# Seven products of halved blocks in place of eight in a down projection

**Profiler page.** One profiled execution on the slowest core, in us unless ns is written; L12 is line 12 of the kernel. 1 busy time (PEld: TensorE's weight loads), 2 busy tenths in 40 slices (PEclk: granted clock), 3 DMA queues, 4 the chain that ended last, 5 costly groups with the idle time before them and its releaser, 6 DMA issues.

```text
span 2493.3 us, 36991 instructions; the slowest of 8 cores (2472.5 to 2493.3 us)
## 1 busy us (share of the span) xinstructions
PE 2390.5 (96%) x11072; PEld 1081.8 (43%) x11072; DVE 1227.1 (49%) x2195; ACT 822.9 (33%) x1334; POOL 205.5 (8%) x168
## 2 busy tenths in 40 slices
PE   5789999789999999999999999999999999999998
PEld 2334434334444444444444444444444444444454
DVE  6867665566433664346633655326543466333212
ACT  5354153141221614234241523216142252413041
POOL 1210210121010001100011001100011000110010
PEclk9999999899999999999999999999999999999999
DMA  9999678999755645565546645556455655455453
GB/s 181 255 223 226 160 186 194 190 221 224 233 171 193 191 137 183 177 205 173 170 139 205 210 148 173 170 188 197 143 169 167 204 194 163 151 161 178 136 177 127
DMA packets 203720, 454.72 MB, mean 182 GB/s; under 512 B 98128, under 2 KB 98128, under 8 KB 203536
## 3 DMA queue, kind: packets, MB, share of 16 engines
q1 hardware_dynamic: 189136, 399.93, 50.8%
q0 software_dynamic: 14400, 52.44, 13.4%
HBM read 422.94 MB, written 60.82 MB: 194 GB/s over the span
## 4 chain that ended last, share of the span: by engine, by line
PE 78%; DMA 9%; DVE 5%; SPq 3%; issue 2%; ACT 2%; POOL 0%; DVEq 0%; ACTq 0%; POOLq 0%
PE ps L551 33%; PE ps L510 26%; PE ps L453 4%; PE ps L435 4%; PE ps L428 4%; PE ps L470 4%; PE ps L391 3%; SPq L1365 2%; DMA wF<-wo 1%; DMA s_fr<-wF 1%; DMA wF<-wfk 1%; PE ps L569 1%; DVE bsA L831 1%; DMA TC<-z 1%; DMA TA<-z 1%
## 5 line engine op out<-in xcount | busy, mean ns | idle before, releaser
L551 PE MATMUL ps<-wF,hid 128*128 128x512 bf16 x4096 | 919.7, 380 | 11.9 <-DMA wF<-wfv 10.3
L551 PEld LDWEIGHTS ps<-wF,hid 128*128 128x128 bf16 x4096 | 400.8, 98 | 499.0 <-issue 19.0
L510 PE MATMUL ps<-TB,wF 128*128 128x512 bf16 x2048 | 457.4, 382 | 17.3 <-DMA wF<-wfk 8.9
L510 PE MATMUL ps<-TC,wF 128*128 128x512 bf16 x1984 | 446.2, 381 | 4.3 <-ACT hid L798 3.7
L510 PEld LDWEIGHTS ps<-TB,wF 128*128 128x128 bf16 x2048 | 200.8, 98 | 264.5 <-issue 28.0
L510 PEld LDWEIGHTS ps<-TC,wF 128*128 128x128 bf16 x1984 | 194.6, 98 | 241.5 <-issue 11.7
L800 ACT ACTIVATE hid<-ps,vec 128x512 bf16<-128x512 f32 x256 | 175.4, 690 | 340.6 <-PE ps L510 340.4
L1112 DVE SCALAR_TENSOR_TENSOR acc<-acc,ps 128x512 f32<-128x512 f32 x64 | 43.7, 687 | 358.1 <-PE ps L551 358.1
L798 ACT ACTIVATE hid<-ps 128x512 bf16<-128x512 f32 x256 | 151.8, 594 | 190.1 <-PE ps L510 188.9
L1269 POOL TENSOR_TENSOR acc<-acc,b2q 128x1024 f32<-128x1024 f32 x32 | 75.5, 2358 | 1377.3 <-ACT acc L769 1377.3
L1165 DVE TENSOR_TENSOR hid<-hid 128x512 bf16<-128x512 bf16 x256 | 108.2, 428 | 110.9 <-ACT hid L798 110.8
(11 more groups left out here) (120 smaller groups left out, 1856.8 us busy)
## 6 DMA issues: line engine op xcount, KB each, us to landing
wF<-s_w SPq DMA_DIRECT2D x224, 512.0 KB, 3.9
wF<-s_fk SPq DMA_DIRECT2D x112, 512.0 KB, 5.0
wF<-s_fv SPq DMA_DIRECT2D x96, 512.0 KB, 3.5
wA<-s_kv SPq DMA_DIRECT2D x56, 512.0 KB, 4.5
x<-xcore SPq DMA_DIRECT2D x32, 512.0 KB, 7.4
wF<-wfv POOLq DMA_DIRECT2D x32, 512.0 KB, 9.1
wF<-q POOLq DMA_DIRECT2D x32, 512.0 KB, 10.8
s_w<-wF SPq DMA_DIRECT2D x32, 512.0 KB, 8.8
```

The costliest lines, as they stand in the source:

```text
L510: ins = pe.matmul(up_bank(pos, m)[:], tile[:, o:o + 128], src[:, 512 * k:512 * (k + 1)], start=(i == 0), stop=(i == KT - 1))
L551: ins = pe.matmul(ps[j][:], hid[:, 512 * m + 128 * j:512 * m + 128 * (j + 1)], tile[:, 512 * u:512 * (u + 1)], start=(m == 0), stop=(m == 31))
```

**Old kernel.**

| | before |
|---|---|
| time, median of 3 | 2493.55 us (2492.72 to 2875.41) |
| profiled execution, span of its slowest core | 2493.3 us (slowest of 2472.5 to 2493.3) |
| TensorE matmul busy | 2390.5 us (96%), 11072 matmuls |
| VectorE busy | 1227.1 us (49%) |
| ScalarE busy | 822.9 us (33%) |
| GpSimd busy | 205.5 us (8%) |
| chain that ended last: share of TensorE, of DMA, of VectorE | 78%, 9%, 5% |
| granted TensorE clock, mean of each core | 0.986 to 0.993 |
| DMA | 454.72 MB, mean 182 GB/s |

**Computes.**

```
yn = layernorm(x)
kk = square(relu((0.5*yn + 0.5*shift(yn)) @ Wfk))      # 1024 -> 4096
rr = sigmoid(yn @ Wfr)                                 # 1024 -> 1024
x  = x + rr * (kk @ Wfv)                               # 4096 -> 1024: the first FFN's down projection
x  = layernorm(x_in + x)
y  = silu(layernorm(x) @ w1 + b1)                      # second FFN, dequantized weights
x  = layernorm(x + x + 0.5 * (y @ w2 + b2))
```

**Patch.** For blocks 2 to 7 the first FFN's down projection is computed by the Strassen-Winograd identity on two-by-two blocks: tokens are split in halves (`later`: tokens 256 to 511), the hidden dimension by the second pair of each four slices, and the outputs in halves. Seven products of 32 matmuls each (256 tokens, half of the hidden slices, 512 outputs) take the place of eight. The sums of quarters of `hid` are made by VectorE in place (`combine`), one of them in `TC`. The four sums of weight blocks (T1 to T4) are made once, by VectorE, during stage (1, 1), and kept in HBM; GpSimd's queue loads the blocks and stores the sums. Banks 0 and 1 and banks 2 and 3 hold two sums that go on accumulating from product to product; copies of them on the way are kept in `TB` (`keep_product`, `complete`), and four quarters of the output are gated from there or from PSUM (`gated`). Each product reads its own four weight tiles, 28 a stage where there were 16. The output is the reference's; the order of the sums is another.

```diff
+def seven(pos):
+    b, w = STAGES[pos]
+    return w == 0 and b >= 2
+
+
+DOWN_TILES = [28 if seven(pos) else 16 for pos in range(len(STAGES))]
+FBASE = [FPRE + sum(16 + DOWN_TILES[i] for i in range(pos)) for pos in range(len(STAGES) + 1)]
+FALL = FBASE[-1]
+QBASE = [sum(21 if seven(i) else 14 for i in range(pos)) for pos in range(len(STAGES))]
+PLACE = [(pos, t) for pos in range(len(STAGES)) for t in range(16 + DOWN_TILES[pos])]
+PRODUCTS = ((0, 0, 0), (2, 1, 0), (0, 0, 0), (2, 0, 1), (0, 2, 0), (2, 1, 0), (0, 1, 1))
+PRODUCT_B = ("B11", "B21", "T2", "T1", "T3", "B22", "T4")
...
+FRESH = (0, 1, 3)
...
+        def pieces(s):
+            if s % 3 == 0:
+                return [mr[:, 1024 * i:1024 * (i + 1)] for i in range(4)]
+            of = (ek[0], ek[1], ek[2], bb[0]) if s % 3 == 1 else (bb[1], bb[2], um[0], um[1])
+            return [t[:].bitcast(BF16) for t in of]
...
+        hq = hid[:].rearrange("p (q k a t) -> p q k a t", q=8, k=2, a=2)
+        sq3 = TC[:].rearrange("p (q a t) -> p q a t", q=8, a=2)
+
+        def quarter(g, k, t):
+            return hq[:, 2 * g:2 * g + 2, k, :, 256 * t:256 * (t + 1)]
+
+        def part(i):
+            return TB[:].bitcast(F32)[:, 512 * i:512 * (i + 1)]
...
+            def product(pos, ph, j, u):
+                b = STAGES[pos][0]
+                tile = weights(pos, 16 + 4 * ph + u)
+                bank, which, later = PRODUCTS[ph]
+                if u == 0 and ph == 0:
+                    pe.wait_ge(a_up, 32 * pos + 28 + j + 1)
+                elif u == 0 and ph == 1:
+                    pe.wait_ge(a_up, 32 * pos + 30 + j + 1)
+                elif u == 0 and ph == 2:
+                    pe.wait_ge(v_s, 16 * (b - 2) + 12)
+                    pe.wait_ge(a_pt, 6 * (b - 2) + 2)
+                elif u == 0 and ph == 3:
+                    pe.wait_ge(v_d, 8 * b + 2)
+                elif u == 0 and ph == 4:
+                    pe.wait_ge(a_pt, 6 * (b - 2) + 4)
+                elif u == 0 and ph == 5:
+                    pe.wait_ge(v_s, 16 * (b - 2) + 16)
+                    pe.wait_ge(a_pt, 6 * (b - 2) + 6)
+                elif u == 0:
+                    pe.wait_ge(v_d, 8 * b + 4)
+                if ph == 0:
+                    pe.wait_ge(v_sq, 32 * b + 8 * u + 6)
+                elif ph == 1:
+                    pe.wait_ge(v_sq, 32 * b + 8 * u + 8)
+                for cb in range(4):
+                    q, a = 2 * u + cb // 2, cb % 2
+                    o = 512 * (4 * q + 2 * (which % 2) + a) + 256 * later + 128 * j
+                    of = hid[:, o:o + 128]
+                    if which == 2:
+                        o = 512 * q + 256 * a + 128 * j
+                        of = TC[:, o:o + 128]
+                    ins = pe.matmul(ps[bank + j][:], of, tile[:, 512 * cb:512 * (cb + 1)],
+                                    start=(ph in FRESH and u == 0 and cb == 0),
+                                    stop=(u == 3 and cb == 3), skip_group_check=ph not in FRESH)
+                return ins
+
+            def products(pos, n):
+                ph, second = divmod(n, 2)
+                if ph < 6:
+                    for u in (2 * second, 2 * second + 1):
+                        product(pos, ph, 0, u)
+                        product(pos, ph, 1, u).then_inc(p_dn if u == 3 else p_q, 1)
+                    return
+                for u in range(4):
+                    ins = product(pos, ph, second, u)
+                    if u == 3:
+                        ins.then_inc(p_dn, 1)
+                    elif second:
+                        ins.then_inc(p_q, 1)
...
+                if seven(pos):
+                    for n in range(14):
+                        products(pos, n)
+                        rows.to(pos, 32 + n + 2 * (n // 13))
+                    rows.to(pos, 48)
+                    continue
...
+            def keep_product(pos, ph, i):
+                b = STAGES[pos][0]
+                act.wait_ge(p_dn, 8 * pos + ph + 1)
+                if ph == 3:
+                    act.wait_ge(v_pt, 6 * (b - 2) + 2)
+                for j in range(2):
+                    act.activation(out=part(i + j), in_=ps[PRODUCTS[ph][0] + j][:],
+                                   func=AF.Identity).then_inc(a_pt, 1)
...
+            def combine(b, g, step):
+                n = 16 * (b - 2)
+                if step == 0:
+                    if g == 0:
+                        ve.wait_ge(p_up, 32 * POS[b - 1, 1] + 32)
+                    ve.wait_ge(v_sq, 32 * b + 8 * g + 8)
+                    s3 = sq3[:, 2 * g:2 * g + 2]
+                    ve.tensor_tensor(out=s3, in0=quarter(g, 0, 0), in1=quarter(g, 0, 1),
+                                     op=OP.subtract).then_inc(v_s, 1)
+                    ve.tensor_tensor(out=quarter(g, 0, 1), in0=quarter(g, 0, 1),
+                                     in1=quarter(g, 1, 1), op=OP.add).then_inc(v_s, 1)
+                elif step == 1:
+                    if g == 0:
+                        ve.wait_ge(p_dn, 8 * POS[b, 0] + 1)
+                    ve.wait_ge(v_s, n + 2 * g + 2)
+                    ve.tensor_tensor(out=quarter(g, 0, 0), in0=quarter(g, 0, 1),
+                                     in1=quarter(g, 0, 0), op=OP.subtract).then_inc(v_s, 1)
+                else:
+                    if g == 0:
+                        ve.wait_ge(p_dn, 8 * POS[b, 0] + 2)
+                    ve.wait_ge(v_s, n + 8 + g + 1)
+                    ve.tensor_tensor(out=quarter(g, 1, 0), in0=quarter(g, 1, 0),
+                                     in1=quarter(g, 0, 0), op=OP.subtract).then_inc(v_s, 1)
+
+            def complete(b, ph, i, j, n):
+                pos = POS[b, 0]
+                bank = PRODUCTS[ph][0]
+                ve.wait_ge(p_dn, 8 * pos + ph + 1)
+                ve.wait_ge(a_pt, 6 * (b - 2) + (2, 6, 4)[n // 2 - 1] - 1 + j)
+                ve.tensor_tensor(out=part(i + j), in0=part(i + j), in1=ps[bank + j][:],
+                                 op=OP.add).then_inc(v_d, 1)
+
+            def gated(b, hf, j, src, n):
+                r = half(rr[j], hf)
+                ve.wait_ge(a_fr, 8 * b + 4 * hf + j + 1)
+                if n < 7:
+                    ve.wait_ge(v_d, 8 * b + n)
+                    ins = ve.scalar_tensor_tensor(out=r, in0=r, scalar=1.0, in1=src, op0=OP.add,
+                                                  op1=OP.mult)
+                    ins.then_inc(v_pt, 1)
+                    ve.wait_ge(v_pt, 6 * (b - 2) + n)
+                else:
+                    ve.wait_ge(p_dn, 8 * POS[b, 0] + n)
+                    ve.scalar_tensor_tensor(out=r, in0=r, scalar=1.0, in1=src, op0=OP.add,
+                                            op1=OP.mult).then_inc(v_d, 1)
+                    ve.wait_ge(v_d, 8 * b + n)
+                ve.wait_ge(g_add, 4 * b + j + 1)
+                a = half(acc[b % 2][j], hf)
+                ve.scalar_tensor_tensor(out=a, in0=r, scalar=0.5, in1=a, op0=OP.mult,
+                                        op1=OP.add).then_inc(v_acC, 1)
+                ve.wait_ge(v_acC, 8 * b + n)
+                stats("C", j, hf, a)
...
+            def sum_weights(s):
+                b11, b21, b12, b22 = pieces(s)
+                ve.wait_ge(ldT[s % 3], 64 * (s // 3 + 1))
+                ve.tensor_tensor(out=b11, in0=b12, in1=b11, op=OP.subtract).then_inc(v_tc, 1)
+                ve.tensor_tensor(out=b12, in0=b22, in1=b12, op=OP.subtract).then_inc(v_tc, 1)
+                ve.wait_ge(v_tc, 4 * s + 1)
+                ve.tensor_tensor(out=b22, in0=b22, in1=b11, op=OP.subtract).then_inc(v_tc, 1)
+                ve.wait_ge(v_tc, 4 * s + 3)
+                ve.tensor_tensor(out=b21, in0=b21, in1=b22, op=OP.subtract).then_inc(v_tc, 1)
...
+                    if seven(pos) and m % 8 == 7:
+                        combine(b, m // 8, 0)
+                    if pos == POS[1, 1] and m % 4 == 0 and m >= 4:
+                        sum_weights(m // 4 - 1)
...
+                    for n in range(14):
+                        if n == 1:
+                            for g in range(4):
+                                combine(b, g, 1)
+                        elif n == 3:
+                            complete(b, 1, 0, 0, 2)
+                            complete(b, 1, 0, 1, 2)
+                            for g in range(4):
+                                combine(b, g, 2)
+                            gated(b, 0, 0, part(0), 1)
+                            gated(b, 0, 1, part(1), 2)
+                        elif n == 9:
+                            complete(b, 4, 0, 0, 4)
+                            complete(b, 4, 0, 1, 4)
+                            gated(b, 1, 2, part(0), 3)
+                            gated(b, 1, 3, part(1), 4)
+                        elif n == 11:
+                            complete(b, 5, 2, 0, 6)
+                            complete(b, 5, 2, 1, 6)
+                            for j in range(2):
+                                gated(b, 1, j, part(2 + j), 5 + j)
```

(142 more changed lines are left out.)

30 lines of the change are left out of this document (15 added, 15 removed).

**Estimate beforehand.** The prediction took TensorE to bound the kernel where the change acts, at 0.216 us per matmul of 512 columns. It summed 2493.5 - 41.5 (matmuls) + 27 (handover waits) = 2479 us, range 2455 to 2502.

**After the run.** The kernel now needs 1.1% more time.

| | before | after |
|---|---|---|
| time, median | 2493.55 us | 2521.79 us |
| ratio after to before | | 1.0108, 95% interval 1.0093 to 1.0123 |
| profiled execution's own time (span of its slowest core) | 2493.3 us | 2520.2 us |
| TensorE matmul busy, matmuls | 2390.5 us, 11072 | 2368.7 us, 10880 |
| VectorE busy | 1227.1 us (49%) | 1327.3 us (53%) |

The change made the kernel 1.1% slower: 192 matmuls fewer, and 28 us more. (A time such as 2875.41 us is that of an execution in which one die ran at a lower clock; the ratios leave these out.)

The account below looks back on a forecast made before the run.

Parts of the forecast that it names:

- Matmuls: 32 fewer a block, 6.9 us.: First FFN's down projection, blocks 2 to 7: 256 matmuls become 224, saving 6.9 us a block, 41.5 us in all.
- The 4096 matmuls that the prediction names: Down projection: said to be 4096 matmuls alone, with 11.9 us idle ahead of them, as evidence that TensorE bounds there.
- The weight sums "may cost nearly nothing": Block 1's stage: hold-ups by the weight sums may cost nearly nothing; no time was charged for them.
- The handover, 4.5 us a block, 27 us.: Down to next up projection: last z some 5 us later; TensorE waits 4.5 us in each of six blocks, 27 us.
- 28 weight tiles fit: Changed down projection: twelve more 512 KB tiles a block, each feeding 8 matmuls (1.7 us), expected mostly to fit.
- The way named for a slower end: Weight-tile ring starves at about 300 GB/s needed, transposes slowing loads: 10 us more waits a block, about 2540 us.

**Why the prediction was wrong.**

The prediction was 2479 us (2455 to 2502); measured were 2521.79 us. The change saves 41.5 us of matmuls and pays 68.5 us elsewhere. One part was left out of the prediction's sum, and it is the main cause of the miss: making the weight sums once, in block 1's stage (1, 1), costs 29.5 us there (138.1 us before, 167.7 after), more than the whole loss of 28 us. The other is the handover from the down projection to the next up projection, 39 us where 27 were charged. With the 16.8 MB of loads and stores of the weight sums left out the kernel took as long as before the change (ratio 0.9999) and the stage 142.6 us. With VectorE's sums left out and the transfers kept it stayed at ratio 1.0109 and 173.0 us.

- **Matmuls: 32 fewer a block, 6.9 us.** Right. From the start of the projection's first matmul to the end of its last, with the attention rows in between, it took 79.59 us before and 72.68 after in each of blocks 2 to 6, and 6.9 us less in block 7: 41.5 us in all. (The 4096 matmuls that the prediction names are both down projections of every block; the first FFN's are half of them. The sum does not use that number.)
- **The weight sums "may cost nearly nothing".** This is the step that failed. The term was put at nothing without a look at the DMA engines in that stage. Their share was already 0.55 in its up projection; 11.3 MB of the sums' traffic went there in 85 us and took it to 0.96. TensorE's loads share the engines with the sums' transfers: median landing of the up tiles 11.1 us instead of 4.1, of wo (the attention's output weights) 18.2 instead of 4.0. TensorE then stood idle 12.4 us for wo and 10.9 us for the turned and scaled `TA`, which the next attention projection reads. Of that chain, the transposes took 16.6 us from the first issue to the first scaling (8.3 before), and they were issued 4.1 us behind the start of the down projection (0.4 ahead of it before); some 1.9 us had been spare, and 8.3 + 4.5 - 1.9 = 10.9. Together 23.3 us idle, and most of the rest is the clock: 0.91 and 0.92 over the two projections, where it was 1.00. 25 us of the 29.5 went away with the transfers; 4.4 us stayed with VectorE's work. The two do not simply add: with VectorE's sums left out the stage was 5.3 us longer, not 4.4 shorter. The Trainium skill, DMA: Bandwidth & Descriptors, section "Queues, rings and completion order", says that a DMA engine takes packets from the queues with work in turn. The trace agrees as far as its totals go: in the up projection GpSimd's queue took 45.0% of the engines' time with 3449 packets and SyncE's 50.8% with 3678.
- **The handover, 4.5 us a block, 27 us.** Right in mechanism, too small. The last z (the normalized result that is turned for the next up projection) came 4.5 us later behind the last product (9.3 against 4.8), as forecast. But TensorE's idle time there grew by 4.3 to 5.9 us in blocks 2 to 6 (25.0 us) and by 6.5 us in block 7; the first transposes were issued 7 us later against the last product, and the last z took 0.7 us longer to turn. Behind each gap came matmuls at the lower clock, 0.9 to 1.9 us more than before (7.3 us in blocks 2 to 6). 25.0 + 6.5 + 7.3 makes 39 us for the six blocks, not 27. Gating two quarters of the output before the sixth product instead of behind it took 0.9% off the kernel's time.
- **28 weight tiles fit.** Right: 0.1 us idle ahead of 1152 matmuls, landings 4.8 and 4.9 us.
- **The way named for a slower end** was that the ring of weight tiles starves in the seven products, at 2540 us. The time did end on that side, but the loads that came late were those of another stage.

Sum as measured: 2493.5 - 41.5 + 29.5 + 39 = 2520.5, against 2521.8. That it closes to 1.3 us is in part luck: the terms are medians of the cores while the time is the slowest core's, and all other projections together were 3.8 us shorter in the trace after the change (1256.5 us against 1260.3; in the traces of the other runs 1257.0 to 1263.0). With both costs cut back (transfers left out, two quarters gated early) the kernel took 2472.7 us, ratio 0.9901. With the last rows of the attention scan put behind the last z as well, blocks 2 to 6 saved 4.6 of their 6.9 us each. Part of the rest went to VectorE's lateness at other places: TensorE waited 0.57 and 0.90 us for it inside one block's fill-in matmuls.

What stays open: how the 4.5 us by which the transposes into `TA` were issued later divide between VectorE's sums and its waits for the loads; with the loads and stores left out they were still 2.7 us late. And it wasn't tried whether the same transfers, spread over more stages, would be free.

**What to carry to other kernels.**

A one-time preparation isn't cheap because it is done once: look at the DMA share of the very stage that it is put into, and at what TensorE loads there just in time; here the share was 0.55, and two thirds of 16.8 MB within one up projection took it to 0.96. Fewer matmuls are worth what is left after the end of the stage: where the fill-in work ahead of a handover is already used up, what the last partial sums add on VectorE becomes idle time of TensorE (here 4.5 us for the last z, and 4.3 to 5.9 us of idle time), with slow matmuls behind it. To find what such a gap waits for, look at VectorE's whole order ahead of the last operation, not only at the operations that the change adds.

**What the runs showed of the hardware.**

- The transfers of the weight sums came late themselves, and so did everything beside them: a stored sum of 256 KB held in `ek` landed in a median of 11.6 us in the up projection of stage (1, 1), and in 3.8 us for the three of them issued in its down projection. The rate there was 292 GB/s at a share of 0.96, below what the engines moved in single slices of the same stretch (above 400 GB/s), with pieces of 2 KB a row on GpSimd's queue.
- VectorE's sums had acted as a brake on the traffic, as each store waits for them. Without them the up projection of stage (1, 1) took 103.9 us instead of 84.5, its down projection 69.07 instead of 83.16; the sum is 5.3 us worse.
- Some of VectorE's operations took longer beside a GpSimd addition on `acc`, and others didn't. A 128x512 scaling into `TA` takes 0.41 us alone, and beside an addition (2.35 us) a median of 2.4 us, in the traces before and after alike. With the sums' transfers left out, one of the four 128x1024 subtractions beside GpSimd took 2.65 us, as it did on each of the 8 cores, and the other three 0.69 us, as they do alone. GpSimd's four additions took 11.32 us there, 9.3 us before the change:

```profile
739.56 11.32 POOL L1506 TENSOR_TENSOR acc<-acc,x 128x1024 f32<-128x1024 f32 x4 [98.50 <-DVE z L998]
...
741.32 2.65 DVE L1343 TENSOR_TENSOR mr<-mr 128x1024 bf16<-128x1024 bf16 x1
...
744.76 6.60 DVE L1011 TENSOR_SCALAR TA<-TA,vec 128x512 bf16<-128x512 bf16 x4 [0.79 <-DMA TA<-z]
```
